# Local attention layers: query transposes between the passes of a value product, and one wide matmul ahead of each head's maxima

### What does this kernel compute?

```python
def _layer(x, wqkv, qs, ksc, wo, lg, lb, w1, b1, w2, b2):
    h = shift_token(x)
    qkv = h @ wqkv
    q, k, v = jnp.split(qkv, 3, axis=-1)
    ...
    q = l2norm(q) * qs
    k = l2norm(k) * ksc
    q, k = rotary_xpos(q, k)
    o = local_attention(q, k, v)   # windows of 256, masked, softmax over each row's keys
    x = x + o @ wo
    ...
for l in range(DEPTH):             # DEPTH = 2
    x = _layer(x, wqkv[l], q_scale[l], k_scale[l], ...)
```

### Which lines change?

The four passes (k = 0 to 3) of value product 2 now have one group of query transposes ahead of each. And each head's maxima begin with a matmul of the identity (128 rows) with the head's 512 key columns into the first bank of the three that the head uses; the matmuls that follow start that bank afresh, so its result isn't used.

```diff
-                def values_product(t):
+                def values_product(t, between=None):
...
                     for k in range(KT):
+                        if between:
+                            between(k)
                         last = mm(bank, shifted[k][:, t * P:(t + 1) * P], wqkv_s[:, k, 2 * D:3 * D], start=(k == 0), stop=(k == KT - 1))
...
-                def transposed_queries():
-                    pe.wait_ge(rot_done, l * QK + QK)
-                    for n in range(PAIRS):
-                        pe.wait_ge(tr_act, l * (2 * PAIRS) + n + 1)
-                        pe.wait_ge(tr_dve, l * (2 * PAIRS) + n + 1)
-                        transposed(PAIRS + n)
+                def transposed_queries(n):
+                    if n == 0:
+                        pe.wait_ge(rot_done, l * QK + QK)
+                    pe.wait_ge(tr_act, l * (2 * PAIRS) + n + 1)
+                    pe.wait_ge(tr_dve, l * (2 * PAIRS) + n + 1)
+                    transposed(PAIRS + n)
...
                         pe.wait_ge(v_whole, l * QT + QT)
+                    mm(banks[:, 0, :], idR[:], T1c[:, h, :], start=True, stop=True)
                     for qt in range(QT):
...
                 values_product(0)
                 values_product(1)
-                transposed_queries()
-                values_product(2)
+                values_product(2, transposed_queries)
                 values_product(3)
```

### Where does the old version spend its time?

How to read it: one execution, slowest core, us unless ns; L and a number is a source line. 1 busy time by engine, 2 the same in 40 slices (tenths; PEclk the granted TensorE clock), 3 DMA queues, 4 the chain that set the end, 5 groups by cost and what they waited for, 6 DMA issues and landing times.

```text
span 1696.3 us, 24297 instructions
## 1 busy us (share of the span) xinstructions
PE 1650.4 (97%) x6956; PEld 1177.9 (69%) x6956; DVE 1254.5 (74%) x1384; ACT 920.3 (54%) x1143; POOL 745.9 (44%) x514
## 2 busy tenths in 40 slices
PE   7999999999999999999999999989999999999998
PEld 4777777777777777777777777556549678568686
DVE  4888888888888999999999999458575621566312
ACT  5222222222238999999999999338254333346332
POOL 3111111111135798888988888300260234611242
PEclk8999999999999999999999999999996999978999
DMA  5777777777665555555555455000320221120121
GB/s 198 188 185 188 185 189 183 189 182 191 159 188 159 190 169 182 167 184 188 163 182 174 163 178 158 5 4 1 133 71 17 93 75 56 59 75 0 38 93 44
DMA packets 162661, 222.36 MB, mean 131 GB/s; under 512 B 14560, under 2 KB 84576, under 8 KB 161824
## 3 DMA queue, kind: packets, MB, share of 16 engines
q1 hardware_dynamic: 162592, 221.48, 44.7%
HBM read 144.74 MB, written 72.35 MB: 128 GB/s over the span
## 4 chain that ended last, share of the span: by engine, by line
PE 88%; DVE 5%; ACT 4%; issue 2%; DMA 0%; DVEq 0%; SPq 0%; ACTq 0%
PE banks L570 23%; PE banks L650 8%; PE banks L1009 7%; PE banks L637 7%; PE banks L651 7%; PE banks L638 6%; PE banks L603 5%; PE banks L990 3%; PE banks L724 3%; PE banks L851 3%; PE banks L870 2%; PE banks L536 1%; PE banks L900 1%; PE banks L552 1%; ACT banks L1122 1%
## 5 line engine op out<-in xcount | busy, mean ns | idle before, releaser
L1383 DVE TENSOR_REDUCE cross_max<-banks 128x1024 f32 (+1 forms) x272 | 322.8, 1220 | 67.7 <-PE banks L603 67.6
L1420 DVE TENSOR_TENSOR p_lo_ring<-banks,probs_hi_lo 128x1024 fp32r<-128x1024 f32 x272 | 331.5, 1219 | 21.1 <-ACT banks L1122 20.2
L1121 ACT ACTIVATE probs_hi_lo<-banks 128x1024 fp32r<-128x1024 f32 x272 | 279.3, 1027 | 23.1 <-PE banks L638 13.0
L1122 ACT ACTIVATE banks<-banks 128x1024 f32<-128x1024 f32 x272 | 278.0, 1022 | 0.0
L1711 POOL TENSOR_TENSOR ctx_lo<-probs,ctx_hi 128x512 fp32r<-128x512 f32 x64 | 82.3, 1288 | 348.0 <-ACT ctx_hi L1030 348.0
L650 PE MATMUL banks<-probs_hi_lo,v_ring 128*128 128x512 f32 x544 | 226.6, 417 | 5.0 <-DVE p_lo_ring L1420 4.9
L1752 POOL TENSOR_TENSOR den_last<-den_last,p_lo_ring 128x512 f32<-128x512 f32 (+1 forms) x128 | 210.0, 1641 | 41.5 <-DVE p_lo_ring L1420 34.9
L637 PE MATMUL banks<-q_hi_twice,k_ring 128*128 128x512 f32 x544 | 223.8, 411 | 0.0
L1749 POOL TENSOR_TENSOR den_last<-den_last,probs_hi_lo 128x512 f32<-128x512 f32 (+1 forms) x128 | 210.2, 1642 | 15.5 <-ACT probs_hi_lo L1121 6.6
L638 PE MATMUL banks<-q_lo_shift,k_one_ring 65*128 65x512 f32 x544 | 216.3, 398 | 0.0
L651 PE MATMUL banks<-p_lo_ring,v_ring 128*128 128x512 f32 x544 | 214.3, 394 | 0.0
(11 more groups left out here) (242 smaller groups left out, 2989.5 us busy)
## 6 DMA issues: line engine op xcount, KB each, us to landing
k_kept<-probs_hi_lo SPq DMA_DIRECT2D x272, 128.0 KB, 2.3
v_kept<-out_acc SPq DMA_DIRECT2D x68, 512.0 KB, 3.4
k_ring<-k_kept SPq DMA_DIRECT2D x136, 256.0 KB, 2.9
v_ring<-v_kept SPq DMA_DIRECT2D x136, 256.0 KB, 2.7
k_one_ring<-k_kept SPq DMA_DIRECT2D x136, 128.0 KB, 3.3
ffn_ring<-wffn SPq DMA_DIRECT2D x22, 768.0 KB, 4.4
probs<-ctx_t SPq DMA_DIRECT2D x64, 256.0 KB, 4.3
w_qkv_then_out<-wqkv SPq DMA_DIRECT2D x2, 3072.0 KB, 10.9
```

Of the source, the lines that this page charges most:

```text
L1121: nc.scalar.activation(PHR[:, k, :, :], bank[:], ACT.Exp, scale=SCALE_A).then_inc(e_hi, 1)
L1122: nc.scalar.activation(bank[:], bank[:], ACT.Exp, scale=SCALE_A).then_inc(e_done, 1)
L1383: nc.vector.tensor_reduce(CMX[:, 2 * p:2 * p + 2, qt, at].rearrange("p h c -> p (h c)"), SP[bank][:], AX_X, ALU.max).then_inc(ap_used, 1)
L1420: tt(PLR[:, k, :, :], bank[:], PHR[:, k, :, :], ALU.subtract).then_inc(pl_done, 1)
```

### How long did it take before?

| | |
|---|---|
| median of 3 runs | 1694.09 us (1692.1 to 1701.14) |
| the profiled execution: its own time / its span | 1698.28 us / 1696.3 us |
| mean granted TensorE clock | 0.967 |
| PE / DVE / ACT / POOL busy | 97% / 74% / 54% / 44% |
| maxima of all heads, second layer (1502.65 to 1524.90 us) | 22.25 us, granted clock 0.58 |
| chain that ended last, by engine | PE 88%, DVE 5%, ACT 4% |

### Faster or slower?

Change in run time: -0.96%.

The changed kernel takes 1678.38 us (median of 4 runs, 1675.45 to 1680.53) against 1695.55 us before: a ratio of 0.9904, 95% interval 0.9877 to 0.9932, or 1% faster: clear of noise, though less than 2%. Measured once more, on another occasion, it took 1677.34 us (ratio 0.9892, 0.9851 to 0.9932). The profiled execution took 1680.53 us with a span of 1678.6 us.

The account below looks back on a forecast made before the run. TensorE's own stream was taken to set a local layer's end. Gaps 2.0, maxima 5.1, scores about 2 and values about 1 gave 10 us per layer: 1694 - 20 = 1674, say 1676 us, range 1671 to 1698.

Parts of the forecast that it names:

- the hold: Both local layers: the wider work keeps the clock at 2.4 GHz, slightly likelier than not; a midway fall in one gives 1685.
- "most of" TensorE's stream: Local layers, between key products and first values: most of TensorE's stream runs at 1.2 GHz.
- The gaps: Query transposes: value product 2's four passes fill their gaps, 2.0 us off TensorE's chain per layer, nearly sure.
- The maxima: Eight heads with their new matmuls and row matmuls: 16.4 us at held clock, 5.1 saved from 21.5 us.
- The scores: Scores of two heads: the stage waits for head 0's exponentials and ends about 2 us sooner.
- The values: First values, at half clock before the change: about 1 us sooner if the clock holds.
- The sum: Both local layers: 10 us saved per layer, 20 in two; 1674, say 1676 as some meets ScalarE's and VectorE's chains.
- The way to the other side: Local layers: clock falls as before, new matmuls cost 6.4 us, gaps return 4, kernel ends at 1697; same 0.41, slower 0.05.

### Why was the prediction right, and where its terms were off?

**The main cause: the clock.** TensorE is busy without a gap through the eight heads' maxima, so this stage lasts as long as its clock says. Before, the granted clock fell from 2.4 to 1.2 GHz some 4 us into the maxima and stayed there until the values were under way (1274.3 to 1301.6 us and 1506.4 to 1537.1 us); the stage took 21.53 and 22.25 us in the two layers. With one 512-column matmul per head added the clock stayed at 2.4 GHz and it took 16.74 and 16.73 us. Both profiled executions of the changed kernel show this, and the times and mean clocks of the other six fit it (all eight 1675.4 to 1680.5 us, 0.981 to 0.984). The parts taken singly show that the matmuls do it: with them alone the kernel took 1685.7 us and the maxima 16.73 us at a clock of 1.00; with the filled gaps alone 1691.05 us and 21.5 us at 0.61 and 0.60.

**Forecasting the hold was in part luck.** The prediction took it as slightly likelier than not. For it stood that more of the time columns stream; against it, that the scores, with wider matmuls, stayed at 0.50. The runs don't bear out that reason as it stands, as the same columns in four pieces per head held the clock in some executions only. So this was a choice at near even odds which came out, and the time hangs on it. Its 0.54 for "faster" can stand only for this hold, as its own 1676 us is 1.1% below 1694. And one step reads too much into the rows: "most of" TensorE's stream between the key products and the first values was to run at 1.2 GHz. The granted clock over these 49.15 us of the first layer is 0.75, so it was half.

The Trainium skill, page "TensorE: Matmul & The Clock Gate", section "What's actually happening", says that a gate passes part of the clock's pulses and that recent activity opens it. By that the trace agrees: windows of 1 us read 0.50 or 1.00 except where the clock changes within them, and more work made the stage shorter. The Trainium skill, same page, section "HAM oscillation — how this bites in real kernels", puts falls down to idle gaps in the matmul stream. Here the measurement decides otherwise: before, PE was busy for 21.53 of 21.53 us (by rows whose ends are modelled) in the stage in which the clock fell.

**The gaps: right in kind, small by a quarter.** The prediction gave 2.0 us per layer, the sum of the idle times ahead of the transposes (0.45, 0.79 and 0.80 us). With the gaps filled and nothing else changed, the way from key transposes to maxima shortened by 2.55 and 2.39 us. Idle time in a row begins where the matmul before is modelled to end, and a group of transposes is drawn 0.60 to 0.63 us long where the next matmul can start after 0.44. From start to start the three groups stood at 1.05, 1.43 and 1.42 us, so with 0.44 each 2.6 us were to be had.

**The maxima: 16.4 us forecast, 16.7 us measured, and the terms were right.** Eight heads with their row matmuls at full clock were set at 14.5 us, and take 14.51 us in the kernel with all eight wide matmuls bunched ahead of them. The rest is where the stage is cut: the first wide matmul starts 0.73 us ahead of its head's first product, and part of that is time in which TensorE finished the values products anyway. From key transposes to scores, which leaves this out, the changed kernel took 33.63 and 33.71 us. Without wide matmuls it would have been 31.90 us at full clock, an estimate from 17.39 us (gaps filled, nothing else) and 14.51 us. That is 0.22 to 0.23 us for each wide matmul, where 0.23 us was set.

**The scores: 2 us sooner forecast, 1.9 us measured** (7.68 to 5.82 us). At full clock TensorE is done early and then stands for 1.5 us, waiting until ScalarE and VectorE have head 0's exponentials ready.

**The values: 1 us forecast, 0.5 us measured.** This is the term that missed. It took the stage's opening from 1.2 to 2.4 GHz and left the rest as it was. That is what the first layer shows where no fall came: in one execution with each matmul cut into four, the values took 27.78 us against 29.01 us before. But in the changed kernel's profiled execution the clock fell after all, at 1318.1 us in the first layer, and at 1516.1 and 1543.4 us in the second. The stage by stretch, before, then changed, then cut into four (first and second layer each):

```profile
1298.86:1327.87 29.01, 27.21 (x190) 26.31 (x190) 23.30 (x20) 19.25 (x21) 3.67 (x5) 0.95 0.00 1
1532.58:1563.63 31.05, 29.24 (x190) 28.35 (x190) 23.73 (x20) 19.25 (x21) 4.38 (x6) 0.88 0.00 1
...
1291.18:1319.70 28.52, 26.71 (x188) 25.85 (x189) 23.71 (x20) 18.68 (x21) 3.92 (x6) 0.97 0.00 1
1515.37:1545.87 30.50, 28.70 (x188) 27.85 (x189) 23.72 (x20) 18.68 (x21) 4.34 (x6) 0.90 0.00 1
...
1295.11:1322.89 27.78, 25.97 (x189) 25.12 (x189) 23.32 (x20) 18.67 (x21) 3.67 (x5) 1.00 0.00 1
1516.89:1544.68 27.79, 25.98 (x188) 25.12 (x189) 23.32 (x20) 18.68 (x21) 3.67 (x5) 1.00 0.00 1
```

Each fall came within 1 us of a wait of TensorE, of 1.50 us ahead of the values or 1.75 us ahead of the last head's. The waits alone don't explain it: the same waits, of 1.49 and 1.75 us, stood in the execution that kept 1.00. What brings these falls stays open.

**The sum.** The layers gave 10.2 and 10.7 us where 10 each was forecast. The kernel gained 17.2 us by the medians and 17.7 us by the profiled spans, as about 3 us was lost in parts that the diff doesn't touch. The prediction's 1676 us lies 2.4 us from the median. It had set 2 us aside for ScalarE's and VectorE's chains; what was lost fits short stretches at 1.2 GHz elsewhere instead (a granted clock of 0.93 against 0.95 over 1090 to 1190 us), and it isn't shown that the change has a part in that.

**The way to the other side didn't come up.** A clock falling as before, with the matmuls as pure cost, was to show 1697 us (its terms, 1694 + 6.4 - 4, give 1696.4). It was close by: with each matmul cut into four, three of ten executions took 1677 to 1678 us and four took 1697 to 1704 us.

**What stays open** is the property that counts. One matmul of 512 columns per head held the clock through the maxima in all three profiled executions that had it, and the mean clocks of ten more (0.980 to 0.984) fit that; five of the 13 were without the filled gaps. Four of 128 columns, or the eight bunched ahead of the first head, did so in some only, so neither the filled gaps nor the number of added columns alone explains it. One matmul of 256 columns held in its profiled execution, and by the mean clock in three of four. Whether the width of the matmul counts, or the weight loads that four pieces add, and whether its 128 rows matter, wasn't separated.

### What carries over to other kernels?

In a stage where PE shows no idle time, read the granted clock as well: 21.5 us at 0.61 is not 21.5 us of work, and a stage of small matmuls can be made faster by adding one large one per head, as here (16.7 us). Put it between the small ones, whole, and judge it on many executions: with the matmuls cut into four, the one profile showed a clock that held (1678.05 us) in a kernel whose median is 1687.34 us. For what a filled gap brings, take the difference from start to start; the idle time in the row gave 2.04 us where 2.55 us came. And price an added instruction over a stretch whose ends it doesn't move: by the maxima alone a wide matmul seems to cost 0.28 us, by the whole way to the scores 0.22.

### What did the runs show of the hardware?

- The granted clock fell with TensorE busy all the time, and identical instructions held it in one layer and lost it in the next of the same execution (the bunched matmuls: 1.00 over 16.87 us, then 0.65 over a stretch of 12 us with PE busy throughout).
- The spread of a kernel's times can go with its clock: cut into four, the matmuls gave 1677 to 1704 us at mean clocks from 0.985 down to 0.966, whole 1675 to 1681 us at 0.981 to 0.984.
- A 512-column matmul by the identity, put between 128-column ones, cost 0.22 to 0.23 us at full clock. With 256 columns it was about 0.10 us: 32.72 us from key transposes to scores, less the estimated 31.90, by eight.
